# Bringing cross-attention values into token order on chip, and y2 one step earlier, in a decoder layer kernel

## The edit

The store to `o_scr`, the load of `vtm`, its transpose and the eviction `valT` go. ScalarE writes four copies of `vn` (TOK = 4), each multiplied by a 0/1 column which keeps the rows of token r in a head, so that `vsel[:, d, h, r]` holds for each row its own token and zero for the other three. TensorE multiplies, for each of the 8 channels d within a row and each of the two sequences, `vsel` of 64 rows with `wo8`, Wo laid out per row, and accumulates the eight in PSUM. `wo8` is a new load behind `mk`, and VectorE waits for both before stage B. y2 comes at lag 3 in place of 4, x2 at 4 in place of 5, the ranks at 5 in place of 6, and the loops have one step fewer. In VectorE's step the order becomes scores, rank, values, sums, y2, gate (it was scores, rank, y2, values, gate, sums). `y3` of the last stage shares `nB`'s memory.

```diff
@@ constants, layouts
+    row_of = (np.arange(P)[:, None] // CH % TOK == np.arange(TOK)[None, :]).astype(np.float32)
+        "wo8": np.tile(np.asarray(inputs["L0_xattn_wo_w"]).T.reshape(CH, DK, C), (2 * TOK, 1, 1)),
@@ SyncE
                     sp.dma_start(mk[:, :, :], a["mk"]).then_inc(sem("mk_in"), 16)
+                    sp.dma_start(wo8[:, :, :], a["wo8"]).then_inc(sem("mk_in"), 16)
...
-                b, e, d = s - 1, s - 3, s - 4
-                if live(d):
-
-                    need(sp, "valT_tr", d - 2)
-                    need(sp, "o_stored", d, 32, 32)
-                    sp.dma_start(vtm[:, par, :], o_scr[bass.ds(d * P * C, P * C)].rearrange("(t c) -> t c", c=C)).then_inc(slot_sem("vtm_in", par), 16)
+                b = s - 1
...
-                if live(e):
-
-                    need(sp, "vn_done", e, 2, 2)
-                    for u in range(2):
-                        dst = o_scr[bass.ds((e * 2 + u) * SEQ * C, SEQ * C)].rearrange("(h r k d) -> (r k) h d", h=H, r=TOK, d=DK)
-                        sp.dma_start(dst, vn[u * SEQ:(u + 1) * SEQ, :, :].rearrange("p g (w d) -> p (g w) d", d=DK)).then_inc(sem("o_stored"), 16)
@@ GpSimd
-                b, d, q = s - 1, s - 4, s - 6
+                b, d, q = s - 1, s - 3, s - 5
@@ TensorE, in front of the transposes of the probabilities
-                if live(d):
-
-                    need_slot(pe, "vtm_in", d, par)
-                    need(pe, "y2_done", d - 1)
-                    pe.transpose(ps[:, 0, 0:P], vtm[:, par, :], ident[:, :]).then_inc(sem("valT_tr"), 1)
@@ TensorE, in front of the values
-                if live(d):
-
-                    need(pe, "valT_ev", d)
-                    pe.matmul(ps[:, 0, P:2 * P], valT[:, :], xwT[:, 3, :], start=True, stop=True).then_inc(sem("wo_done"), 1)
@@ TensorE, behind the values
+                if live(d):
+
+                    if d == 0:
+                        pe.wait_ge(sem("mk_in"), 32)
+                    need(pe, "vsel_done", d)
+                    need(pe, "y2_done", d - 1)
+                    for k in range(DK):
+                        for u in range(2):
+                            half_p = slice(u * SEQ, (u + 1) * SEQ)
+                            mm = pe.matmul(ps[half_p, 0, P:2 * P], vsel[half_p, d % 2, k, :, :].rearrange("p h r -> p (h r)"), wo8[half_p, k, :],
+                                           start=(k == 0), stop=(k == DK - 1))
+                    mm.then_inc(sem("wo_done"), 1)
@@ ScalarE, at the head of its step
+                if live(d):
+
+                    if d == 0:
+                        act.wait_ge(sem("ffn_in"), 16 * 7)
+                    need(act, "vn_done", d, 2, 2)
+                    need(act, "wo_done", d - 2)
+                    for k in range(TOK):
+                        mm = act.activation(vsel[:, d % 2, :, :, k].rearrange("p d h -> p h d"), vn[:, :, :].rearrange("p g (w d) -> p (g w) d", d=DK),
+                                            ACT.Identity, scale=route[:, ROW_OF + k:ROW_OF + k + 1])
+                    mm.then_inc(sem("vsel_done"), 1)
...
-                if live(d):
-                    need(act, "valT_tr", d)
-                    act.activation(valT[:, :], ps[:, 0, 0:P], ACT.Copy).then_inc(sem("valT_ev"), 1)
@@ VectorE
-                need(dve, "o_stored", c - 1, 32, 32)
+                need(dve, "vsel_done", c - 1)
...
+            def y2_sum(d):
+                need(dve, "x1o_done", d)
+                need(dve, "y2c_done", d - 1)
+                need(dve, "wo_done", d)
+                dve.tensor_tensor(y2[:, :], ps[:, 0, P:2 * P], x1[:, at(d), :].rearrange("p o c -> p (o c)"), ALU.add).then_inc(sem("y2_done"), 1)
+                moments(1, "ln2", d, y2[:, :])
...
                 if live(c):
                     values(c)
+                if live(b):
+                    sums(b)
+                if live(d):
+                    y2_sum(d)
                 if live(r):
...
-                if live(b):
-                    sums(b)
@@ VectorE, written out ahead of the loop
             values(1)
             sums(2)
+            y2_sum(0)
             kq_thirds(ITEMS - 1)
@@ all engines
-            for s in range(4, ITEMS + 6):
+            for s in range(4, ITEMS + 5):
```

More of the change, by code:

```diff
@@ L45 @@
 QK_SIZE = 2 * PAIRS * P * P
+ROW_OF = 2 * E + 1 + P
 WARM_UP = 10
@@ L104, in const_tables @@
     part[np.arange(3 * E), E + np.repeat(np.arange(3), E)] = 1.0
-    return {"c_slot": slot, "c_route": np.concatenate([prio, base, run, tri], axis=1), "c_part": part, "c_fill": fill, "c_ids": ids,
+    return {"c_slot": slot, "c_route": np.concatenate([prio, base, run, tri, row_of], axis=1), "c_part": part, "c_fill": fill, "c_ids": ids,
             "c_left": left, "c_right": right.reshape(R0, H * SEQ)}
@@ L113, in build @@
     v_scr = nc.dram_tensor("v_scr", [ITEMS * P * C], FP32, kind="Internal").ap()
-    o_scr = nc.dram_tensor("o_scr", [ITEMS * P * C], FP32, kind="Internal").ap()
     bkt = nc.dram_tensor("bkt", [E * CAP, ROW], FP32, kind="Internal").ap()
@@ L145, in build @@
         br = sb("br", [BIAS_ROWS, 2, H * SEQ], BF16)
-        xwT = sb("xwT", [C, 4, C])
+        xwT = sb("xwT", [C, 3, C])
+        wo8 = sb("wo8", [P, DK, C])
         qb = sb("qb", [C, 1])
@@ L167, in build @@
         exp_g = sb("exp_g", [3 * E, OVER], BF16)
-        route = sb("route", [P, 2 * E + 1 + P])
+        route = sb("route", [P, 2 * E + 1 + P + TOK])
         slot = sb("slot", [SLOTS, SLOT_W])
@@ L212, in build @@
         vn = sb("vn", [P, HP, 2 * DK])
-        vtm = sb("vtm", [P, 2, C])
-        valT = sb("valT", [C, P])
+        vsel = sb("vsel", [P, 2, DK, H, TOK])
         y2 = sb("y2", [P, C])
@@ L243, in build @@
         gtT = sb("gtT", [P, 2, F])
-        y3 = sb("y3", [P, 4, C])
         st3 = sb("st3", [P, 4, 6])
@@ L250, in build @@
         yo = zs[:, 0:TILES, :]
+        y3 = nB[:, :, :].rearrange("p s (t c) -> p (s t) c", c=C)[:, 0:TILES, :]
         ps = ctx.enter_context(nc.psum_tensor("ps", [P, 8, 512], FP32))
@@ L443, in _ @@
             sp.dma_start(land, xt[0:RUNS, 0:RUN, :].rearrange("p r c -> p (r c)")).then_inc(sem("land_in"), 16)
-            for s in range(5, ITEMS + 4):
+            for s in range(5, ITEMS + 1):
                 load_qk(s, s % 2)
@@ L732, in phase_bc @@
             def phase_bc(s, par, between=None):
-                b, c, d = s - 1, s - 2, s - 4
-                r, q6 = s - 5, s - 6
+                b, c, d = s - 1, s - 2, s - 3
+                r, q5 = s - 4, s - 5
                 if s == 1:
@@ L753, in phase_bc @@
                             mm.then_inc(sem("SB_done"), 1)
[L754 to L760, removed]
-                if live(d):
-                    need_slot(pe, "vtm_in", d, par)
-                    need(pe, "y2_done", d - 1)
-                    pe.transpose(ps[:, 0, 0:P], vtm[:, par, :], ident[:, :]).then_inc(sem("valT_tr"), 1)
+                if live(q5):
+                    need(pe, "oh_done", q5)
+                    need(pe, "pos_done", q5 - 1)
+                    counts(q5)
+                    pe.matmul(ps[:, 7, P:P + E], tri[:, :], oh[:, q5, :], start=False, stop=True).then_inc(sem("rank_done"), 1)
                 if live(c):
@@ L986, in phase_bc @@
             def phase_bc(s, par, between=None):
-                b, c, d = s - 1, s - 2, s - 4
-                r = s - 5
+                b, c, d = s - 1, s - 2, s - 3
+                r = s - 4
+                if live(d):
[7 more added lines that the diff above has]
+                    mm.then_inc(sem("vsel_done"), 1)
                 if live(s):
@@ L1294, in sums @@
                 dve.reciprocal(iB[:, b % 2, :], sumB[:, :]).then_inc(sem("iB_done"), 1)
+            def y2_sum(d):
[4 more added lines that the diff above has]
+                moments(1, "ln2", d, y2[:, :])
             def phase_bc(s, par):
-                b, c, d = s - 1, s - 2, s - 4
-                r, q = s - 5, s - 6
+                b, c, d = s - 1, s - 2, s - 3
+                r, q = s - 4, s - 5
                 if live(b):
                     scores(b)
+                if s == 4:
+                    dve.wait_ge(sem("wgr_done"), 1)
+                    dve.tensor_tensor(wR[:, :], ps[:, 7, 0:E], wg_r[:, :], ALU.mult).then_inc(sem("wR_done"), 1)
                 if live(q):
@@ L1331, in phase_bc @@
                     dve.tensor_scalar(oh[:, r, :], lpri, lpm[:, 0:1], None, ALU.is_equal).then_inc(sem("oh_done"), 1)
-                if live(b):
-                    sums(b)
[L1334 to L1338, removed]
+            dve.wait_ge(sem("mk_in"), 32)
             weights_sum(ITEMS - 1)
@@ L1445, in layouts @@
         "bvT": bT[2],
-        "xwT": np.stack([np.asarray(inputs[f"L0_xattn_{n}_w"]).T for n in ("wq", "wk", "wv", "wo")], axis=1),
+        "xwT": np.stack([np.asarray(inputs[f"L0_xattn_{n}_w"]).T for n in ("wq", "wk", "wv")], axis=1),
+        "wo8": np.tile(np.asarray(inputs["L0_xattn_wo_w"]).T.reshape(CH, DK, C), (2 * TOK, 1, 1)),
```

## What the kernel has to compute

```python
x = layernorm(x + self_attn(x))          # 16 heads of 64, alibi, causal
x = layernorm(x + cross(x, ctx, m, m))   # 16 heads of 8
x = layernorm(x + moe(x))                # 8 experts, one per token
# cross:
Q = (q @ wq_w.T + wq_b).reshape(b, H, S, DK)     # a plain reshape: head h holds tokens 4h..4h+3
K = (k @ wk_w.T + wk_b).reshape(b, H, S, DK)
V = (v @ wv_w.T + wv_b).reshape(b, H, S, DK)
attn = softmax(Q @ K^T * DK**-0.5 + mask) * mask1
val  = (attn @ V).reshape(b, S, -1)              # back to 128 channels of a token
return val @ wo_w.T + wo_b
```

## Where the time went without the edit

| | |
|---|---|
| median of 3 runs | 275.28 us (274.89 to 278.27) |
| the profiled execution: its time / its span | 277.6 us / 275.4 us |
| PE busy | 226.0 us (82%) |
| DVE busy | 166.8 us (61%) |
| ACT busy | 112.4 us (41%) |
| POOL busy | 103.7 us (38%) |
| mean granted TensorE clock | 0.847 |

### One profiled run, no edit

How to read it: one execution, slowest core, us unless ns; L and a number is a source line. 1 busy time by engine, 2 the same in 40 slices (tenths; PEclk the granted TensorE clock), 3 DMA queues, 4 the chain that set the end, 5 groups by cost and what they waited for, 6 DMA issues and landing times.

```text
span 275.4 us, 4853 instructions
## 1 busy us (share of the span) xinstructions
PE 226.0 (82%) x1683; PEld 162.4 (59%) x1683; DVE 166.8 (61%) x455; ACT 112.4 (41%) x254; POOL 103.7 (38%) x110
## 2 busy tenths in 40 slices
PE   7879998999999989898969187599968447999940
PEld 3757474757575747564859177487956323587620
DVE  0666566666676776857493653669694543076660
ACT  1220523444444435358671643466442220455410
POOL 7001403030303030213373356548967222128675
PEclk9999999999999999998666656888695755599985
DMA  4953705011414141991960739979032100531000
GB/s 157 294 189 70 287 2 155 4 47 62 164 62 164 59 166 60 218 99 41 126 67 0 122 47 165 88 54 95 22 28 38 22 20 19 152 103 34 21 23 2
DMA packets 73913, 24.44 MB, mean 89 GB/s; under 512 B 61929, under 2 KB 70568, under 8 KB 73762
## 3 DMA queue, kind: packets, MB, share of 16 engines
q1 hardware_dynamic: 71554, 21.40, 38.4%
q0 software_dynamic: 864, 1.33, 1.6%
q10 hardware_dynamic: 1472, 1.41, 1.5%
HBM read 13.78 MB, written 10.53 MB: 88 GB/s over the span
## 4 chain that ended last, share of the span: by engine, by line
PE 40%; DVE 14%; issue 13%; POOL 13%; DMA 8%; SPq 6%; ACT 3%; POOLq 1%; ACTq 0%; DVEq 0%
PE ps L658 5%; PE ps L799 5%; PE ps L644 4%; POOL out L548 4%; PE ps L614 4%; PE ps L603 4%; SPq L402 3%; PE ps L634 3%; DMA vtm<-o_scr 3%; DMA wo<-in_wo 3%; POOL nB L516 3%; POOL nA L488 2%; PE ps L828 2%; DVE zs L1220 2%; POOL rs L544 2%
## 5 line engine op out<-in xcount | busy, mean ns | idle before, releaser
L488 POOL TENSOR_TENSOR nA<-eA,iA 128x1024 f32<-128x1024 f32 x8 | 15.5, 1932 | 83.2 <-DVE iA L1178 83.2
L614 PE MATMUL ps<-mT,xTa 128*64 128x512 f32 x128 | 29.2, 597 | 3.7 <-DVE zs L1220 3.7
L959 ACT ACTIVATE Zs<-ps 128x512 f32<-128x512 f32 x32 | 18.8, 597 | 28.3 <-PE ps L614 28.3
L799 PE MATMUL ps<-vbd,pT 128*128 128x128 f32 x128 | 23.7, 362 | 5.8 <-ACT pT L1006 5.7
L799 PEld LDWEIGHTS ps<-vbd,pT 128*128 128x128 f32 x128 | 22.8, 276 | 6.4 <-issue 6.4
L603 PE MATMUL ps<-xTa,gT 128*128 128x128 f32 x224 | 26.4, 276 | 0.0
L603 PEld LDWEIGHTS ps<-xTa,gT 128*128 128x128 f32 x224 | 25.6, 192 | 1.0 <-issue 1.0
L506 POOL TENSOR_TENSOR pA<-sB,mB 128x512 f32<-128x512 f32 x16 | 17.0, 1061 | 18.3 <-DVE mB L1277 18.2
L516 POOL TENSOR_TENSOR nB<-eA,mk 128x512 f32<-128x512 f32 x16 | 20.3, 1293 | 7.1 <-ACT eA L1019 7.0
L1236 DVE TENSOR_REDUCE mA<-ps 128x16 f32<-128x1024 f32 x8 | 9.8, 1225 | 17.1 <-PE ps L644 15.2
L614 PEld LDWEIGHTS ps<-mT,xTa 128*64 128x64 f32 x128 | 9.3, 136 | 17.9 <-issue 13.5
(11 more groups left out here) (199 smaller groups left out, 459.1 us busy)
## 6 DMA issues: line engine op xcount, KB each, us to landing
bkt<-xt SPq DMA_DIRECT2D x8, 520.0 KB, 3.4
qk_scr<-qk SPq DMA_DIRECT2D x8, 384.0 KB, 2.4
qk<-qk_scr SPq DMA_DIRECT2D x16, 192.0 KB, 5.3
w<-in_w SPq DMA_DIRECT2D x1, 2048.0 KB
xt<-in_c_fill SPq DMA_DIRECT2D x1, 975.0 KB, 6.2
wq<-in_wq SPq DMA_DIRECT2D x2, 258.0 KB, 3.8
wk<-in_wk ACTq DMA_DIRECT2D x2, 256.0 KB, 3.6
xTa<-in_xT SPq DMA_DIRECT2D x2, 256.0 KB, 4.3
```

The costliest lines, as they stand in the source:

```text
L488: pool.tensor_tensor(nA[:, par, :].rearrange("p (h k) -> p h k", k=SEQ), eA[:, :, :], over(iA[:, :], SEQ), ALU.mult).then_inc(sem("nA_done ...
L614: mm = pe.matmul(ps[w * SEQ:(w + 1) * SEQ, k, :], xTa[:, j, b * SEQ:(b + 1) * SEQ], mT[:, w, n * 4:(n + 1) * 4, :], start=True, stop=True)
L799: mm = pe.matmul(val[:, :, q * 2 * DK:(q + 4) * 2 * DK], pTB[:, q, :], vv[:, :, 0:8 * DK], start=True, stop=True)
L959: act.activation(Zs[:, b, g:g + 4, :].rearrange("p g e -> p (g e)"), bank((q + 2) % 4), ACT.Copy).then_inc(sem("Z_ev"), 1)
```

## Forecast, written ahead of the run

No single engine was taken to set the pace: two interleaved rings through VectorE, GpSimd, ScalarE and TensorE gave about 8.2 us an item. 275.3 - 3.5 (drain) + 4 (steady part) - 1.5 (start) gave about 274.3 us, 8 in 10 between 268.5 and 280.5.

## Timing with the edit

Run time went up by 3.6%.

| | before | after |
|---|---|---|
| median, range of four runs | 275.26 us (274.89 to 278.27) | 286.13 us (282.99 to 287.19) |
| ratio of after to before, 95% interval | | 1.0356 [1.0259, 1.0453] |
| the profiled execution: its time / its span | 277.6 / 275.4 us | 287.19 / 285.0 us |
| PE busy | 226.0 us | 239.0 us |
| ACT busy | 112.4 us | 118.9 us |

The change made the kernel 3.6% slower. A ratio is estimated from all executions of the two kernels but those in the chip's slower state, and need not be the quotient of the two medians. The medians are 10.9 us apart and the two profiled executions 9.6: that of the kernel before was 2.3 us above its median, that of the kernel after 1.1. Four points of the two timelines split these 9.6 us: where VectorE starts `vn` of item 0, of item 3 and of item 7, and where ScalarE starts the last exponential of the gate (`lexp`).

What follows compares the result with a forecast made beforehand.

Steps and rivals of the forecast that it cites:

- the steady part: Stage B's repeating steps: later scores and a longer TensorE queue were to cost 1 us net in each of four, +4.
- The products stand between the values and the next scores: In the repeating steps, VectorE waits for the products before y2, delaying the next scores by 1.3 to 2.9 us per two steps.
- The masked copies: At the end of stage B, four added ScalarE copies were to take 0.4 us each, 1.6 together.
- The drain gets 3.5 us shorter: End of stage B: near 7.8 us removed, copies and products added; 2.5 to 4 us shorter, 3.5 taken.
- The start gives 1.5 us: At the start, TensorE's wait for vtm goes, but y2_sum(0) holds kq_thirds(7) and SyncE's queue; 1.5 us credited.
- The products' own price: Sixteen quarter-array products on TensorE, leaving 32 records, were to take 2.2 to 3.7 us.

## Looking back

### Why the prediction was wrong

The prediction was 274.3 us, with 268.5 to 280.5 as its range; measured were 286.13 us, ratio 1.0356 [1.0259, 1.0453]. By the profiled executions it missed by 2.9 us in the steady part (6.9 lost, 4 forecast), 3.0 in the drain at the end of stage B, 2.0 at the start and 2.7 in the expert stage, 10.6 of the 11.8 us; the rest is that the medians are further apart than the profiled executions.

**The main cause.** In the changed kernel ScalarE's queue holds, in this order, the exponential of the gate, the four masked copies, the bf16 copy `qr`, x2 and the eviction `pT`, which the next values need. The change put the gate behind the sums and y2 on VectorE, so the exponential starts 3.57 us behind `vn`, the normalised values, in place of 1.10, and put 1.4 us of copies behind it. That closes a ring inside one step (values, sums, y2, gate, exponential, copies, qr, x2, values) of 11.6 us, where an item took 8.2. It costs this in the two steps in which `qr` is made, from item 3 to item 5: 23.1 us in place of 16.4. With that one exponential moved behind the copies and `qr`, and all else as changed, the kernel took 277.69 us in place of 286.13, and its ratio to the kernel before fell from 1.0356 to 1.0162: by the ratios over half of the loss, by the medians 8.4 of 10.9 us. With the gate and the logits moved ahead of the sums, y2 and the products instead, the exponential untouched in its queue, it took 281.52 us (ratio 1.0183), and the steps fell from 11.5 and 11.6 to 8.2 us, 1.4 and 1.7 us of this because TensorE did the values at the higher clock. Both moves together gave 281.03 us (ratio 1.0205), so they cut the same ring and don't add up.

**"The products stand between the values and the next scores": the wrong step.** The prediction put 1.3 to 2.9 us per two steps on VectorE's wait for the products, gave no working for these two bounds, and took 4 us in all. From item 3 to item 7 the changed kernel lost 6.9 us (39.7 against 32.8), and hardly through the products: with one pair of them in place of eight the steps stayed at 11.6 us and the kernel took 283.77 us. The products run while VectorE does values and sums; y2 of item 4 starts 2.18 us behind its `vn` with or without them, and for items 3 and 5, where they ran in part at the low clock, they held it up by 0.2 and 0.6 us. What was overlooked is the engine between: the prediction followed VectorE's order and never asked what in ScalarE's queue waits for the gate, and what stands behind it. The row for that was in the trace of before, where ScalarE's exponential waited for the gate four times between 182 and 215 us, 6.9 us in all:

```profile
L1023 ACT ACTIVATE lexp<-lsub 128x8 f32<-128x8 f32 x4 | 0.8, 208 | 6.9 <-DVE lsub L1326 6.9
```

The prediction saw that y2, which had filled a wait ahead of the values, now stands ahead of the gate, but counted that delay for the scores alone. In the changed kernel its four waits between 182 and 222 us took 21.0 us.

**The masked copies were priced for the drain alone.** Each was taken as 0.4 us, 1.6 for four; each took 0.5 us and the four, which overlap, 1.4, so the sum was even generous. But they are in the ring in both of its steps: with one copy in place of four these were 0.8 and 1.1 us shorter, and the kernel took 280.71 us (ratio 1.0258).

**"The drain gets 3.5 us shorter": it got 0.5 shorter** (13.6 against 14.1 us from the last `vn` to the last exponential). The store, load and transpose did go. But in the changed kernel the last `vn` starts at 222.02 and its masked copies only at 225.62, behind the exponential, and the products that follow took 3.47 us at the lower clock. With the exponential moved behind the copies the same stretch took 11.5 us, 2.6 shorter than before: the mechanism was sound, and the same queue ate most of it.

**"The start gives 1.5 us": it gave nothing.** The wait for `vtm` went, but `vn` of item 3 starts at 182.3 us against 181.8. On the chain of before `vtm` landed at 176.3 us; beside it ScalarE waited for the load of `qk`, and `valT` and x2 stand behind the `qr` that this load feeds. That wait is in both kernels. ScalarE before, then after:

```profile
175.80 2.00 ACT L993 ACTIVATE qr<-qk 112x1024 bf16<-112x1024 bf16 x1 [5.17 <-DMA qk<-qk_scr]
...
177.86 0.40 ACT L1001 ACTIVATE x<-y2c,rs 128x128 f32<-128x128 f32 x1
```

```profile
175.61 1.98 ACT L998 ACTIVATE qr<-qk 112x1024 bf16<-112x1024 bf16 x1 [0.47 <-DMA qk<-qk_scr]
177.48 0.40 ACT L1003 ACTIVATE x<-y2c,rs 128x128 f32<-128x128 f32 x1
```

So x2 came 0.4 us earlier, and the values behind it took 3.75 us in place of 2.75, as TensorE's mean granted clock was 0.50 there (178.5 to 182.3 us) and 0.72 before (179 to 182 us). The prediction named a reason that worked against the credit: `kq_thirds` of the last item waits for the new y2 of item 0 and SyncE's queue waits for it. It did: the store of `qk` behind it was issued at 165.74 us in place of 163.90, and the load of `qk` no earlier than before (168.39 and 168.51), though two stores and a load of `vtm` are gone from that queue ahead of it.

**The products' own price was right:** 2.2 to 3.7 us forecast; 18.7 / 8 = 2.3 us an item on the page of the profile, 1.96 us at the high and 3.47 at the low clock.

**Not in the prediction: the expert stage.** It has the same instructions, but from the last exponential to the end took 49.4 us in place of 46.6 in the profiled executions. Before, the granted clock was 1.00 from 244 to 248 us; in the changed kernel it was 0.54 from 251 to 255 us, as far into the stage. The profiled execution of the changed kernel was also the slowest of its four (282.99 to 287.19), and in the six kernels of the experiments, which all have the masked copies, the stage took 46.2 to 47.6 us. Whether the change shifts the clock there on average was not settled. It is not the main cause: the loss is on the chain by item 7.

**What was left over.** With the exponential moved, the kernel is still at a ratio of 1.0162 [1.0057, 1.0268] to before. Its profiled span, 275.2 us, is that of before, with +1.6 us from item 3 to 7, -2.6 in the drain and +0.8 in the expert stage; but the profiled execution of the kernel before was 2.3 us above its median, so that the profiles do not show what is left. In that kernel TensorE is busy 16.34 of 17.2 us between items 3 and 5, and the chain goes through the products: only once the ring is cut do they stand on it in every turn. What remains was not taken apart further, and its cause stays open.

### What to carry to other kernels

When an instruction moves to a later place on one engine, look at who waits for it on the others, and at everything that stands behind that waiter in its queue. A tiny instruction (0.2 us of exponential) at the head of a queue that is strictly in order can close a ring through three engines, and then every microsecond on the ring is paid once per step in which it closes. In a software pipeline, price a reordering by each ring's length in one step, not by the idle time of the engine that the change touches.

### What was not expected of the hardware

Less work on TensorE gave a slower TensorE. With one pair of products in place of eight, the mean granted clock over the whole kernel was 0.814 to 0.841 in its four runs, against 0.866 to 0.882. In the profiled executions the mean granted clock was 0.56 between items 3 and 5 (0.80 with all of them), and 0.67 against 0.96 from item 5 to item 7; the levels are 1.2 and 2.4 GHz. The windows of both kernels, from the same view, first one pair, then all eight:

```profile
182.20:205.50 23.30, 18.18 (x135) 15.35 (x137) 13.65 (x43) 11.62 (x26) 14.01 (x15) 0.56 0.28 29
205.50:225.70 20.20, 15.25 (x107) 13.70 (x109) 11.19 (x39) 7.42 (x22) 8.68 (x11) 0.67 0.08 11
```

```profile
182.30:205.40 23.10, 18.96 (x191) 16.70 (x193) 13.65 (x43) 11.58 (x26) 13.09 (x15) 0.80 0.29 30
205.40:222.00 16.60, 14.10 (x163) 12.41 (x165) 11.16 (x38) 7.03 (x22) 8.68 (x11) 0.96 0.09 13
```

The two steps from item 5 to 7 took 20.2 us with one pair and 16.6 with eight. The 3.9 us that the left-out products gave in the drain (9.7 us against 13.6) were nearly lost there.

Products on 64 by 64 parts of the array ran two at a time: 32 records in 1.96 us are 61 ns each, and the values' full-array records of as many columns, 16 in 2.04 us, are 128 ns each, both at the high clock. The Trainium skill, page "TensorEngine Tiling (Array Packing)", section "Overview", lists up to twice the rate where one dimension is 64 or less. Here both are 64, but the two sequences fill two of the four parts, and the factor measured is 128 / 61 = 2.1, about that.
